# Window attention over eight cores: attended values follow the scores on TensorE, and every engine gets a new order

**Profiler page.** The page is one execution under the profiler, slowest core; times in us unless marked ns, Lnnn a source line. Parts: engine busy times, 40 slices in busy tenths (PEclk is TensorE's granted clock), DMA queues, the critical chain, the costliest instruction groups (busy, mean ns, idle before and its releaser), DMA issues. The chain is left out here.

```text
span 675.1 us, 40119 instructions; the slowest of 8 cores (666.6 to 675.1 us)
## 1 busy us (share of the span) xinstructions
PE 567.2 (84%) x18466; PEld 478.6 (71%) x18466; DVE 511.1 (76%) x392; ACT 450.1 (67%) x642; POOL 529.9 (78%) x265
## 2 busy tenths in 40 slices
PE   0000067799999999999999999999999999999995
PEld 0000056678888888888888888888888888888873
DVE  3778846677888777777777778778888887777872
ACT  0000017678878888788877888888888888888761
POOL 0002006798999999999999999999999999999893
PEclk9999969999999999999999999999999999999997
DMA  8999800011333333333333333311111111111112
GB/s 244 327 339 330 302 2 3 3 52 34 93 87 85 83 96 95 95 95 96 96 95 96 95 95 95 96 48 48 50 48 48 48 48 48 48 48 48 48 52 97
DMA packets 12565, 65.01 MB, mean 96 GB/s; under 512 B 1392, under 2 KB 2288, under 8 KB 12528
## 3 DMA queue, kind: packets, MB, share of 16 engines
q1 hardware_dynamic: 12528, 64.56, 30.9%
HBM read 38.86 MB, written 25.69 MB: 96 GB/s over the span
## 5 line engine op out<-in xcount | busy, mean ns | idle before, releaser
L254 POOL TENSOR_TENSOR att<-expd,rden 128x1568 f32<-128x1568 f32 x64 | 226.9, 3546 | 1.2 <-DVE rden L554 1.2
L222 POOL TENSOR_TENSOR xn_low<-pixels,xn_high 128x784 fp32r<-128x784 f32 x64 | 119.3, 1865 | 85.8 <-ACT xn_high L274 85.8
L554 DVE RECIPROCAL rden<-den 128x392 f32<-128x392 f32 x64 | 166.0, 2594 | 0.3
L559 DVE TENSOR_TENSOR pixels<-ps_out,pixels 128x784 f32<-128x784 f32 x64 | 62.4, 975 | 116.9 <-PE ps_out L474 116.9
L240 POOL TENSOR_TENSOR half<-expd 128x784 f32<-128x784 f32 x64 | 119.1, 1860 | 3.2 <-ACT expd L340 2.4
L538 DVE TENSOR_REDUCE smax<-ps_scores 128x392 f32<-128x1568 f32 x64 | 110.9, 1733 | 12.2 <-PE ps_scores L445 12.2
L545 DVE TENSOR_TENSOR expd<-smax,ps_scores 128x1568 f32<-128x1568 f32 x64 | 114.4, 1787 | 2.2
L445 PEld LDWEIGHTS ps_scores<-queries,keys 32*64 32x64 f32 x8192 | 92.5, 130 | 20.9 <-issue 20.5
L445 PE MATMUL ps_scores<-queries,keys 32*64 32x49 f32 x8192 | 101.2, 228 | 3.5 <-issue 2.2
L474 PE MATMUL ps_out<-att_out,w_proj 128*128 128x392 f32 x256 | 96.4, 500 | 1.7 <-PEq L471 1.7
L340 ACT ACTIVATE expd<-expd 128x1568 f32<-128x1568 f32 x64 | 96.6, 1510 | 0.4 <-DVE expd L545 0.4
(11 more groups left out here) (46 smaller groups left out, 795.9 us busy)
## 6 DMA issues: line engine op xcount, KB each, us to landing
pixels<-x SPq DMA_DIRECT2D x47, 784.0 KB, 20.2
out<-pixels SPq DMA_DIRECT2D x31, 784.0 KB, 5.4
pixels<-x SPq DMA_DIRECT2D x4, 196.0 KB, 22.0
out<-pixels SPq DMA_DIRECT2D x2, 392.0 KB, 2.7
w_qkv<-w_qkv_t SPq DMA_DIRECT2D x1, 192.0 KB, 8.3
w_proj<-w_proj_t SPq DMA_DIRECT2D x1, 64.0 KB, 8.3
group<-group_mean SPq DMA_DIRECT2D x1, 64.0 KB, 8.4
```

The source lines that it names most:

```text
L222: pool.tensor_tensor(xn_low[:, u % RING, :], unit_pixels(u), plain(xn_high[:, u % RING, :]), ALU.subtract).then_inc(s_low, 1)
L254: pool.tensor_tensor(att[:, u % RING, :, :], expd[:, u % EXPS, :, :], rden[:, u % 2, :].unsqueeze(1).broadcast_to([P, NH, PN]), ALU.mult). ...
L554: dve.reciprocal(rden[:, u % 2, :], den[:, u % 2, :]).then_inc(s_r, 1)
```

**Starting point.**

| what | value |
|---|---|
| median of three runs | 695.91 us (678.18, 695.91, 730.44) |
| profiled execution, its own time | 676.95 us |
| profiled execution, span of the slowest core | 675.1 us (all cores 666.6 to 675.1) |
| TensorE matmul busy | 567.2 us (84%) |
| TensorE weight load busy | 478.6 us (71%) |
| GpSimd busy | 529.9 us (78%) |
| VectorE busy | 511.1 us (76%) |
| ScalarE busy | 450.1 us (67%) |

**Reference program.**

```python
v = group_norm(x, groups=32)                   # mean and variance of 4 channels x all pixels
xw = windows of 7 x 7 of v                     # 1024 windows of N = 49 tokens
qkv = einsum('bcxy,oc->boxy', xw, w_qkv)       # 128 -> 3 x 128 channels
q, k, v = split(qkv); heads of 32 channels
scores = einsum('bnhd,bmhd->bnmh', q, k) * 32 ** -0.5
attn = softmax(scores, axis=-1)
out = einsum('bnmh,bmhd->bnhd', attn, v)
out = einsum('bchw,oc->bohw', windows back to image, w_proj)
return x + out
```

**Change tried.** On TensorE one step was: attend(u-4), second values(u-3), second keys(u), project(u-4), first keys(u+1), first queries(u+1), scores(u), second queries(u+1), first values(u-2). It becomes: project(u-5), first queries(u+1), second values(u-3), second keys(u+1), scores(u), attend(u-4), second queries(u+1), first values(u-2), first keys(u+2). The single banks swap roles, the lists of ScalarE, GpSimd and VectorE are reordered to match, the small results of the group normalisation land in `ps_out`, and TensorE's filler matmuls ahead of the first unit are wider and stand in other places: 24 before the last strips are counted, 10 during the aggregation of the statistics and 4 before the coefficients, instead of 14 and 12 narrower ones.

```diff
--- before.py
+++ after.py
@@ -41,7 +41,7 @@
     EXPS = 4
     assert NUNIT * UTOK == PIXELS and STRIPS * STRIP == PIXELS and STRIPS == 2 * SLOTS
 
-    WARM_COUNT, WARM_COEF = 14, 12
+    WARM_COUNT, WARM_MEAN, WARM_COEF = 24, 10, 4
     DEV, SPREAD, GROUP_STEPS = 1, 2, 4
     COEF_STEPS = 2
 
@@ -259,7 +259,7 @@
                 if u >= RING:
                     low_part(u)
 
-            steps([(normalise_attention, -2), (next_low_part, 3), (sum_halves, 0), (sum_heads, 0)])
+            steps([(next_low_part, 3), (normalise_attention, -2), (sum_halves, 0), (sum_heads, 0)])
 
         @block.scalar
         def _(act):
@@ -270,7 +270,7 @@
             def high_part(u):
                 loaded(u)
 
-                need(act, s_k_ps, 2 * (u - RING + 1))
+                need(act, s_q_ps, 2 * (u - RING + 1))
                 act.activation(xn_high[:, u % RING, :], unit_pixels(u), ACT.Copy).then_inc(s_xh, 1)
 
             for u in range(RING):
@@ -317,22 +317,22 @@
                                ACT.Copy).then_inc(copied, 1)
 
             def copy_first_k(u):
-                copy_k(u, 0, ps_even, s_even)
+                copy_k(u, 0, ps_odd, s_odd)
 
             def copy_first_q(u):
-                copy_q(u, 0, ps_odd, s_odd)
+                copy_q(u, 0, ps_even, s_even)
 
             def copy_second_q(u):
-                copy_q(u, 1, ps_even, s_even)
+                copy_q(u, 1, ps_odd, s_odd)
 
             def copy_first_v(u):
-                copy_v(u, 0, ps_odd, s_odd)
+                copy_v(u, 0, ps_even, s_even)
 
             def copy_second_v(u):
-                copy_v(u, 1, ps_even, s_even)
+                copy_v(u, 1, ps_odd, s_odd)
 
             def copy_second_k(u):
-                copy_k(u, 1, ps_odd, s_odd)
+                copy_k(u, 1, ps_even, s_even)
 
             def exp(u):
                 a = expd[:, u % EXPS, :, :]
@@ -347,38 +347,40 @@
                                ps_o[:, :, 0:PN].rearrange("p j (a n) -> p j a n", n=N),
                                ACT.Copy).then_inc(s_o, 1)
 
-            steps([(copy_attended, -4), (copy_second_k, 0), (copy_second_v, -3), (copy_first_k, 1),
-                   (next_high_part, 2), (copy_first_q, 1), (exp, -1), (copy_second_q, 1),
-                   (copy_first_v, -2), (normalise, -1)])
+            steps([(copy_second_k, 0), (copy_second_v, -4), (exp, -2), (copy_attended, -5),
+                   (copy_second_q, 0), (next_high_part, 2), (copy_first_v, -3), (copy_first_k, 1),
+                   (copy_first_q, 1), (normalise, -2)])
 
         @block.tensor
         def _(pe):
             def keep_warm(matmuls):
 
                 for _ in range(matmuls):
-                    pe.matmul(ps_odd[:, 0:2 * C], xn_high[:, 0, 0:C], xn_high[:, 0, 0:2 * C],
+                    pe.matmul(ps_odd[:, 0:TOK], xn_high[:, 0, 0:C], xn_high[:, 0, 0:TOK],
                               start=True, stop=True)
 
             pe.wait_ge(s_xh, 1)
-            pe.wait_ge(s_bn, STRIPS - 2)
+            pe.wait_ge(s_bn, STRIPS - 4)
             keep_warm(WARM_COUNT)
+            pe.wait_ge(s_bn, STRIPS)
+            keep_warm(WARM_MEAN)
+
 
             pe.wait_ge(s_w, 48)
             pe.wait_ge(s_mv, 1)
-            pe.matmul(ps_even[:, GCOL:GCOL + 1], group[:, :], mv[:, 0:1], start=True,
+            pe.matmul(ps_o[:, 0, GCOL:GCOL + 1], group[:, :], mv[:, 0:1], start=True,
                       stop=True).then_inc(s_gm, 1)
             pe.wait_ge(s_c, SPREAD)
-            pe.matmul(ps_even[:, GCOL:GCOL + 1], group[:, :], spread[:, :], start=True,
+            pe.matmul(ps_o[:, 0, GCOL:GCOL + 1], group[:, :], spread[:, :], start=True,
                       stop=True).then_inc(s_gv, 1)
             pe.wait_ge(s_pad, 3)
             keep_warm(WARM_COEF)
             pe.wait_ge(s_cp, COEF_STEPS)
             for w in range(2):
-                mm = pe.matmul(ps_even[:, GCOL - w:GCOL - w + 1], w_qkv[:, w * C:(w + 1) * C],
+                mm = pe.matmul(ps_o[:, 1, GCOL - w:GCOL - w + 1], w_qkv[:, w * C:(w + 1) * C],
                                coef[:, 1:2], start=True, stop=True)
             mm.then_inc(s_bias_ps, 1)
             pe.wait_ge(s_wl, 1)
-            pe.wait_ge(s_bias, 1)
 
             def three_passes(ps, w, u, o):
 
@@ -403,38 +405,35 @@
             def first_k(u):
                 pe.wait_ge(s_low, 1).then_inc(s_low, -1)
                 if u > 0:
-                    pe.wait_ge(s_even, 1).then_inc(s_even, -1)
-                three_passes(ps_even, 1, u, 0).then_inc(s_k_ps, 1)
+                    pe.wait_ge(s_odd, 1).then_inc(s_odd, -1)
+                three_passes(ps_odd, 1, u, 0).then_inc(s_k_ps, 1)
 
             def first_q(u):
                 if u > 0:
-                    pe.wait_ge(s_odd, 1).then_inc(s_odd, -1)
-                three_passes(ps_odd, 0, u, 0).then_inc(s_q_ps, 1)
+                    pe.wait_ge(s_even, 1).then_inc(s_even, -1)
+                three_passes(ps_even, 0, u, 0).then_inc(s_q_ps, 1)
+
+            def second_k(u):
+                pe.wait_ge(s_even, 1).then_inc(s_even, -1)
+                three_passes(ps_even, 1, u, 1).then_inc(s_k_ps, 1)
 
             def second_q(u):
-                pe.wait_ge(s_even, 1).then_inc(s_even, -1)
-                three_passes(ps_even, 0, u, 1).then_inc(s_q_ps, 1)
-
-            def second_k(u):
                 pe.wait_ge(s_odd, 1).then_inc(s_odd, -1)
-                three_passes(ps_odd, 1, u, 1).then_inc(s_k_ps, 1)
+                three_passes(ps_odd, 0, u, 1).then_inc(s_q_ps, 1)
 
             def first_v(u):
                 pe.wait_ge(s_xn, 1).then_inc(s_xn, -1)
-                if u != NUNIT - 3:
-                    pe.wait_ge(s_odd, 1).then_inc(s_odd, -1)
-                project_v(u, 0, ps_odd).then_inc(s_v_ps, 1)
+                pe.wait_ge(s_even, 1).then_inc(s_even, -1)
+                project_v(u, 0, ps_even).then_inc(s_v_ps, 1)
 
             def second_v(u):
-                if u < NUNIT - 3:
-                    pe.wait_ge(s_even, 1).then_inc(s_even, -1)
-                project_v(u, 1, ps_even).then_inc(s_v_ps, 1)
+                pe.wait_ge(s_odd, 1).then_inc(s_odd, -1)
+                project_v(u, 1, ps_odd).then_inc(s_v_ps, 1)
 
             def scores(u):
 
 
-                if u == NUNIT - 1:
-                    pe.wait_ge(s_odd, 1).then_inc(s_odd, -1)
+
                 if u > 0:
                     pe.wait_ge(s_free, 1).then_inc(s_free, -1)
                 for a in range(PAIRS):
@@ -450,9 +449,8 @@
             def attend(u):
 
 
-                if u >= NUNIT - 4:
+                if u == NUNIT - 1:
                     pe.wait_ge(s_even, 1).then_inc(s_even, -1)
-                if u == NUNIT - 1:
                     pe.wait_ge(s_odd, 1).then_inc(s_odd, -1)
                 pe.wait_ge(s_att, 1).then_inc(s_att, -1)
                 if u > 0:
@@ -476,22 +474,22 @@
                 mm.then_inc(s_p, 1)
 
             def step(t):
-                for stage, offset in ((attend, -4), (second_v, -3), (second_k, 0), (project, -4),
-                                      (first_k, 1), (first_q, 1), (scores, 0), (second_q, 1),
-                                      (first_v, -2)):
+                for stage, offset in ((project, -5), (first_q, 1), (second_v, -3), (second_k, 1),
+                                      (scores, 0), (attend, -4), (second_q, 1), (first_v, -2),
+                                      (first_k, 2)):
                     if 0 <= t + offset < NUNIT:
                         stage(t + offset)
 
 
 
             FULL = 5
-            TURNS = (NUNIT - 1 - FULL) // 2
-            for t in range(-1, FULL):
+            TURNS = (NUNIT - 2 - FULL) // 2
+            for t in range(-2, FULL):
                 step(t)
             with pe.Fori(0, TURNS):
                 step(FULL)
                 step(FULL + 1)
-            for t in range(FULL + 2 * TURNS, NUNIT + 4):
+            for t in range(FULL + 2 * TURNS, NUNIT + 5):
                 step(t)
 
         @block.vector
@@ -511,7 +509,7 @@
 
             dve.wait_ge(s_mv, 1)
             dve.wait_ge(s_gm, 1)
-            dve.tensor_tensor(dev[:, :], mv[:, 0:1], ps_even[:, GCOL:GCOL + 1],
+            dve.tensor_tensor(dev[:, :], mv[:, 0:1], ps_o[:, 0, GCOL:GCOL + 1],
                               ALU.subtract).then_inc(s_c, 1)
             dve.wait_ge(s_c, DEV)
             dve.scalar_tensor_tensor(spread[:, :], dev[:, :], dev[:, :], mv[:, 1:2], ALU.mult,
@@ -519,7 +517,7 @@
 
             dve.tensor_tensor(minus_mean[:, :], dev[:, :], mv[:, 0:1], ALU.subtract).then_inc(s_c, 1)
             dve.wait_ge(s_gv, 1)
-            dve.tensor_scalar(gvar[:, :], ps_even[:, GCOL:GCOL + 1], EPS, None, ALU.add).then_inc(s_c, 1)
+            dve.tensor_scalar(gvar[:, :], ps_o[:, 0, GCOL:GCOL + 1], EPS, None, ALU.add).then_inc(s_c, 1)
 
 
             dve.wait_ge(s_wh, 1)
@@ -527,8 +525,8 @@
                                      coef[:, 0:1], plain(w_high[:, :, :]).rearrange("p a c -> p (a c)"),
```

(6 more changed lines are left out.)

**After the run.** The kernel now needs 3.4% more time.

| what | before | after |
|---|---|---|
| time, from one comparison | 676.5 and 678.2 us | 699.1 to 701.7 us (median 700.3) |
| ratio | 1 | 1.034, 95% interval 1.029 to 1.039 |
| span of the slowest core | 675.1 us | 697.3 us |

A forecast was written before the change was run, and what follows sets the result against it. TensorE was taken to set the pace, its matmuls busy 419.26 of 420 us in the full pipeline. From 677 us, 3 us for the loop and 3 us for the head were subtracted, giving 671 us, range 658 to 688.

The forecast's parts named there:

- Filling and draining go about as before: Both ends of the pipeline: no change in time, since the last projection stands at the very start of its added step.
- The crossing saved in every unit: TensorE loop: attend directly behind scores removes one of two waits behind full-array matmuls; net 0.05 us a unit, 3 us over 64.
- What I had set against it: TensorE loop: first keys and first queries no longer adjoin, so fp32r passes are entered four times a unit instead of three.
- The head: Before the first unit: four fillers instead of twelve, no wait for the bias and a warmer engine should give 3 us.
- the warmer engine: Ahead of the first keys, whose slow first matmul took 0.66 us: a part of the 3 us expected there, not sized alone.
- The strongest way to be slower: TensorE waiting every unit for a late ScalarE copy: 0.3 us a unit, about 693 us; chance 0.13 for over 2% slower.

**Why the prediction was wrong.**

**The main cause.** The loop became 10.2 us faster and the two ends 32.4 us slower, which makes the 22 us. At the ends TensorE's program stands outside its loop, and the new order puts more of it there. From 187 to 633 us, while the loop goes over the same code, `q8 instruction` starts no packet and TensorE has no stop without a releaser; each of the twelve stops outside ends 2.2 to 2.7 us after the start of a packet. I read this as code that has to be brought in while it runs, and as an engine that stops for lack of instructions. The kernel after has 22.2 us of such stops and the kernel before 5.7 us, so they are half of what the ends lost. With eight more steps written out and nothing else changed, the new order took 731.3 instead of 700 us: 13.0 us a step instead of 8.46 in the loop. That the stops are a matter of instructions is shown by moving the program: with 64 filler matmuls added in idle time, the stops moved by 64 matmuls through the stages (from 75, 113 and 23 matmuls left in a stage to 11, 49 and 87), and with the old filler matmuls, 12 fewer, they moved by 11 or 12 the other way. Between two stops that follow directly lie 127 or 128 pairs of weight load and matmul: in the kernel after, the stop at 162.08 us ended with 22 matmuls of the scores left, and the next came 105 matmuls into the attended values, which makes 127; with the old fillers one ended with 63 matmuls of the scores left (139.33 us) and the next with 63 of the attended values left (143.22 us), which makes 63 + 65, or 128. `q8 instruction` moved 0.38 MB in 23 packets instead of 0.29 MB in 18, and the eight more steps written out brought 18 packets for their 4,608 matmuls and weight loads, some 128 pairs each. On the core that was read in each kernel, no two packets start less than 3.2 us apart, while 128 matmuls of scores with their weight loads, which are 256 instructions, take 1.5 us.

A stop took up to 2.5 us, and 11 of the 12 stand in scores and attended values, whose matmuls of 49 columns go through 128 pairs in 1.4 to 1.5 us.

**"Filling and draining go about as before."** This is the step that failed: it put the cost of both ends at nothing. I had looked at where the last projection stands in its added step, and not at what an added step costs. Up to unit 8 the kernel after lost 12.1 us, and from unit 61 to the end 20.3 us. The new offsets put 15 steps outside the loop instead of 11, with the work of 8 units instead of 6; one of the two is there because the loop takes two steps a turn and a full step is left over. With the old order and only two more steps written out at the end, the kernel took 688.8 instead of 678.0 us; but 9.3 us of that came in the drain (from the first maximum of unit 63 to the end), whose code was only moved, and moving alone costs nearly as much (below). So what the two steps cost by themselves is not shown by it.

**What the order adds.** In written-out code with a full pipeline a step cost 12.9 to 13.3 us in the new order and 11.0 to 11.6 us in the old one. Attended values directly behind the scores looked like the reason, and that is not shown: with them put behind the first values in the written-out steps alone, the ratio to the kernel before went from 1.034 to 1.028, with intervals that overlap. The stops fell there from 22.2 to 15.4 us, but the projection waited 4.7 us longer for ScalarE's copy. With them put ahead of the second keys there was no gain at all (703.6 us).

**Luck of the kernel before.** Some 8 us of the loss hang on where the old code happened to stand. With 64 more filler matmuls in idle time the kernel before takes 687.1 us, its stops 14.2 instead of 5.7 us, and its drain 35.4 instead of 26.7 us, with 6.8 instead of 0.8 us of stops in it. The same 64 matmuls in the kernel after give 703.6 us, with 22.8 us of stops, so between the two moved kernels the difference is 16.5 us, not 22, and that of the stops 8.6 us. For a program whose stops move with the number of instructions ahead of them, as these did with 64 matmuls more, a comparison of two orders is also one of two places.

**The crossing saved in every unit.** I had said that attend behind the scores saves one wait behind full-size matmuls, 0.05 us net. The loop did gain, but three times as much and mostly by another way, so this step was right in its sign alone. A unit went from 8.61 to 8.46 us, 0.15 us, and units 8 to 61 gave 10.2 us where I had put 3 on the whole. The crossing itself is worth 0.045 us: the first attended value starts 0.16 us after the matmul ahead of it instead of 0.205. That the weight load does not run ahead there can be read in the kernel before: the scores' first weight load and first matmul both start at 413.64 us and those of the attended values at 416.74, while in the passes a weight load starts 0.17 us ahead of its matmul (413.20 and 413.37). The larger part, 0.18 us, stands behind the projection. There the first keys of the kernel before waited in every unit for ScalarE's copy of the second values out of `ps_even`, and from the last matmul of the projection to the second one behind it went 0.69 us; it is 0.51 us now. What I had set against it is there too: the fp32r passes behind the values are entered in 0.41 us, twice a unit, where the one entry of before took 0.30. These prices are distances read from the two traces, in which all units of the loop agree; no run took one of them alone.

**The head.** I expected 3 us from fewer fillers and no wait for the bias. From the end of the aggregation to the first keys it went from 5.8 to 3.9 us, so 1.9 us. No run shows the warmer engine that I had counted on: the first matmul of the first keys took 0.66 us in both kernels, and the granted clock from 90 to 100 us was 0.52 before and 0.50 after. The gain was given back at once. From the first keys to the first maximum the old kernel took 7.2 us and the new one 12.7 us. In the new order first queries and second keys both use `ps_even`, and second queries and the next first keys both use `ps_odd`. In the loop other stages stand between each of these pairs; in the first steps those stages do not exist yet. So TensorE waits for the copy of ScalarE each time, as the timeline of the kernel after shows:

```profile
95.70 0.59 ACT L301 ACTIVATE queries<-ps_even,bias 128x392 f32<-128x392 f32 x1 [0.31 <-PE ps_even L391]
96.41 0.29 PEld L389 LDWEIGHTS ps_even<-xn_high,w_high 128*128 128x128 f32 x1 [1.26 <-issue]
96.44 0.66 PE L389 MATMUL ps_even<-xn_high,w_high 128*128 128x392 f32 x1 [0.77 <-PEq L417]
```

Three such waits of 0.77 us stand ahead of the first maximum. So does one octet more, the second keys of unit 1: seven octets of three passes precede the first scores instead of six. This part is read from the traces; no run took it alone. Putting the old fillers back changed the time by nothing that can be measured (1.032 against 1.034).

**The strongest way to be slower.** I had named a copy by ScalarE that TensorE waits for in every unit, 0.3 us each. In the loop there is only a small one, the 0.11 us twice a unit told above, and it is more than paid for behind the projection. The kernel became slower by another way.

**What stays open.** The 32.4 us that the ends lost are 16.5 us of stops and a rest that I cannot divide cleanly. In it are the slower clock (mean 0.84 instead of 1.00 from unit 0 to unit 8), the waits for the banks in the first steps, and the two steps more that must run (71 instead of 69). Why two kernels with the same code behind unit 63 drain in 27 or 36 us is shown to hang on the place of the code, and the stops in it (0.8 us against 5.7 and 6.8) are half of the difference or more. What keeps the packets of `q8 instruction` at least 3.2 us apart, and when the next one is asked for, was not found: 42.2, 32.9 and 39.9 us were measured for the drain of the new order, and 26.7, 36.0 and 35.4 us for that of the old one.

**What to carry to other kernels.**

Where an engine's program is a loop with written-out ends, price the ends by themselves: count the steps that a new pipeline depth puts outside the loop and take what such a step costs from the same trace, as it can be half as much again as one in the loop (13.0 us against 8.46 here). Here 11 of the 12 stops stood in the two stages of many tiny matmuls, so a new order should be judged over the whole span and not by its loop alone. And before a difference of one per cent between two orders is believed, move the code by half the distance of two stops, here by 64 matmuls in idle time, and measure again.

**What the runs showed of the hardware that I had not expected.**

- Sixty-four matmuls in idle time, long before the critical part, made a kernel 1.2% slower (687.1 against 678.7 us), with no other change.
- The end of the loop cost too: in the kernel after, no packet of `q8 instruction` starts for 447 us, from the one at 186.3 to the one at 633.57 us, and TensorE has a stop of 2.03 us that ends at 635.81.
- The stops seem to carry a second price, which the traces suggest and no run took alone. After one of some 2 us the matmuls of 392 columns often follow each other after 0.33 us, as they do below at a granted clock of 0.50 (165.2 to 171.8 us), instead of after the 0.18 us of the loop, at 1.00 (184.6 to 633 us). This timeline of the kernel after has the stop and what follows:

```profile
165.83 0.55 PE L462 MATMUL ps_out<-att,values 49*32 49x49 f32 x23 [2.20 <-issue]
...
166.80 0.53 PE L390 MATMUL ps_odd<-xn_low,w_high 128*128 128x392 f32 x1
...
167.13 0.53 PE L391 MATMUL ps_odd<-xn_high,w_low 128*128 128x392 f32 x1
```

- The mean granted clock can flatter the head. On core 7 of the kernel before it reads 1.00 between 90 and 100 us, while the first matmuls of 392 columns there start 0.33 us apart, at 95.23 and 95.56 us. From 100.26 us on the distances on this core are down to 0.18 us. In the kernel after, with its new fillers, the first ones are also 0.33 us apart (93.83 and 94.16 us), there at a granted clock of 0.50 (93.5 to 98.5 us).
